# A fused attention and expert kernel: a two-phase first part, and a new order of work in the rounds

**Trace summary.** How to read it: one execution, slowest core, us unless ns; L and a number is a source line. 1 busy time by engine, 2 the same in 40 slices (tenths; PEclk the granted TensorE clock), 3 DMA queues, 4 the chain that set the end, 5 groups by cost and what they waited for, 6 DMA issues and landing times. The chain is left out here.

```text
span 2149.9 us, 44431 instructions
## 1 busy us (share of the span) xinstructions
PE 2042.5 (95%) x17512; PEld 1245.6 (58%) x17512; DVE 1631.8 (76%) x3050; ACT 1542.3 (72%) x3258; POOL 740.6 (34%) x718
## 2 busy tenths in 40 slices
PE   6937799999999999999999999999999999899997
PEld 3524366656565666566655655566656665577454
DVE  5445687787887788777877787878877787666997
ACT  3403477878887887887887778788788788675764
POOL 3057152224231342142321423044214232244766
PEclk9965899999999999999999999999999999999999
DMA  5793320013211331132211321133113311300434
GB/s 178 270 147 24 51 52 18 13 30 53 41 32 42 58 53 37 36 59 48 47 36 33 53 42 50 34 48 53 37 36 59 53 42 36 100 21 16 123 121 152
DMA packets 108721, 130.92 MB, mean 61 GB/s; under 512 B 41106, under 2 KB 84628, under 8 KB 106980
## 3 DMA queue, kind: packets, MB, share of 16 engines
q1 hardware_dynamic: 99428, 108.90, 22.3%
q0 software_dynamic: 9088, 19.22, 3.7%
HBM read 83.97 MB, written 43.59 MB: 59 GB/s over the span
## 5 line engine op out<-in xcount | busy, mean ns | idle before, releaser
L1253 DVE TENSOR_REDUCE part<-bank 128x1 f32<-128x512 f32 (+3 forms) x2304 | 1354.6, 640 | 393.9 <-PE bank L978 298.6
L832 ACT ACTIVATE zone<-bank 128x512 f32<-128x512 f32 (+3 forms) x2304 | 1155.8, 570 | 454.0 <-PE bank L999 283.3
L978 PE MATMUL bank<-k_op,q_op 48*128 48x512 f32 (+3 forms) x2304 | 834.4, 491 | 22.9 <-DMA k_op<-qk_d 15.9
L999 PE MATMUL bank<-q_op,k_op 50*128 50x512 f32 (+3 forms) x2304 | 814.2, 476 | 35.2 <-DMA q_op<-rows 32.6
L1029 PE MATMUL bank<-zone,v_op 128*17 128x512 f32 (+3 forms) x4608 | 572.5, 569 | 3.6 <-ACT zone L832 3.4
L999 PEld LDWEIGHTS bank<-q_op,k_op 50*128 50x128 f32 x2304 | 351.9, 188 | 278.5 <-issue 110.1
L978 PEld LDWEIGHTS bank<-k_op,q_op 48*128 48x128 f32 x2304 | 357.2, 190 | 211.4 <-issue 104.4
L727 POOL TENSOR_TENSOR tanh<-tanh,zone 128x512 f32<-128x512 f32 x160 | 205.2, 1282 | 695.0 <-ACT tanh L853 694.6
L1082 PE MATMUL bank<-slab_xt,w_sb 64*128 64x256 f32 x2560 | 399.7, 382 | 0.1
L1096 PE MATMUL bank<-w_sb,zone 64*128 64x256 f32 x2560 | 386.2, 381 | 3.1 <-DVE part L1253 2.5
L1096 PEld LDWEIGHTS bank<-w_sb,zone 64*128 64x128 f32 x2560 | 286.6, 187 | 35.0 <-issue 9.7
(11 more groups left out here) (126 smaller groups left out, 1246.3 us busy)
## 6 DMA issues: line engine op xcount, KB each, us to landing
qk_d<-zone SPq DMA_DIRECT2D x16, 1024.0 KB, 5.4
q_op<-qk_d SPq DMA_DIRECT2D x48, 256.0 KB, 6.1
k_op<-qk_d SPq DMA_DIRECT2D x48, 256.0 KB, 6.3
y_d<-y_sb SPq DMA_DIRECT2D x40, 256.0 KB, 2.0
w_sb<-in_w SPq DMA_DIRECT2D x32, 256.0 KB
w_sb<-in_w SPq DMA_DIRECT2D x8, 1024.0 KB
zone<-in_x SPq DMA_DIRECT2D x8, 512.0 KB, 8.2
xn_d<-zone SPq DMA_DIRECT2D x8, 512.0 KB, 8.7
```

Of the source, the lines that this page charges most:

```text
L832: s.activation(prob[:, k % P_SLOTS, off:], bank[plan.bank[x]][:, 0:CH - off], ACT.Exp).then_inc(s_done, 1)
L978: last = t.matmul(o[:, 0:w], q_[own, i * P:(i + 1) * P], km[own, j * CH:j * CH + w], start=True, stop=True)
L999: last = t.matmul(o[:, 0:CH - off], k_[own, b * P:(b + 1) * P], q[own, c * CH + off:(c + 1) * CH], start=True, stop=True)
L1253: v.tensor_reduce(part[:, h, i, j:j + 1], bank[plan.bank[x]][:, 0:w], AX.X, ALU.max).then_inc(m_free, 1)
```

**Timings so far.**

| | before |
|---|---|
| time, median of 3 runs (lowest to highest) | 2153.63 us (2153.18 to 2154.70) |
| the profiled execution's own time | 2151.6 us |
| its span | 2149.9 us |
| TensorE busy | 2042.5 us (95%) |
| VectorE busy | 1631.8 us (76%) |
| ScalarE busy | 1542.3 us (72%) |
| GpSimd busy | 740.6 us (34%) |
| mean granted TensorE clock | 0.97 |

**Computes.**

```python
xn = _layernorm(x)                                   # no gain, no bias
# attention on xn: causal, softmax in f32
q, k, v = split(xn @ in_proj_weight.T)               # q / sqrt(16)
attn = softmax(q @ k.T + mask) @ v @ out_proj_weight.T
# mixture of experts on xn
scores = softmax(xn @ wg);  gates, idx = top_k(scores, 2)
gates = gates / clip(sum(gates), EPS)
loc = cumsum(one_hot(idx), 0) - 1 + offsets          # second choices behind all first ones
keep = loc < C;  pos = where(keep, idx * C + loc, E * C)
disp = zeros.at[pos].set(xn)                         # one buffer of C slots per expert
y = silu(disp @ fc1_w.T + fc1_b) @ fc2_w + fc2_b
ffn = layernorm(xn + sum(gates * y[pos])) * ln_gamma + ln_beta
out = x + attn + ffn
```

**Patch.** The three strings are replaced by others of the same letters (same work, other order and banks). The loop over chunks of the first part is unrolled and split. All chunks' norms, transposes and logits come early, the logits in matmuls of their own; q, k, v of chunks 0 and 1 are interleaved with them, and those of chunks 2 to 7 come after, with the routing's steps on VectorE and TensorE between them. The transposed chunks are all kept, in the buffers of the expert weights; the normalized chunk has four buffers instead of two. Round 0's q and k operands are loaded chunk by chunk; the first expert's weights are loaded after the third R of round 0. The scatter waits for the positions only, and the gate factors come after them. In the first and last round VectorE instead of GpSimd does the division's product; the last round loads attention output one chunk at a time, two chunks ahead.

```diff
-    "M0M1M2M3M4M5M6M0M1R2M3M4M5M6M0M1M2M3M4M5M6S0M1S2M3S4S5M6S1M0M2R3M4M6S5M1M0M2VM3S5M4S6M5M1VM0M6S2M3M4S5S1M0M6M2"
+    "M0M1M2M3M4M5M6M0M1M2M3M4R5M6M0M1M2M3M4M5M6M0M1M2M3M4M5R6S0M1S2M3M4S5S0M6S1M5M0M2M3S4M1M6M4S5M0S5M2S3M1M5VS3S6"
...
+QK_BANKS, LOGITS_BANK = (2, 3, 4), 5
...
-        xn = [view(2048 + i * 1024, 1024).rearrange("p (j d) -> p j d", j=TPC) for i in range(2)]
-        xt = [view(4096 + i * 1024, 1024).rearrange("p (c t) -> p c t", c=DC) for i in range(2)]
+        xn = [view(2048 + i * 1024, 1024).rearrange("p (j d) -> p j d", j=TPC) for i in range(4)]
+        xt = [flat[c // 2][:, c % 2 * DC * CH:(c % 2 + 1) * DC * CH].rearrange("p (d t) -> p d t", d=DC) for c in range(NC)]
...
         def _(sp):
+            load_x(0)
+            load_x(1)
             sp.dma_start(wq_sb[:, :, 0:3 * D], wqkv.rearrange("(c p) f -> p c f", p=P)).then_inc(const_dma, 16)
...
+            def load_first(c):
+                sp.wait_ge(split_store[c % 2], 32 * (c // 2 + 1))
+                for g in range(3):
+                    for op, parts, first in ((q_op, Q_PARTS, 0), (k_op, K_PARTS, D)):
+                        for h in range(2):
+                            a, row = HALF * h + g * DH, first + h * DH
+                            sp.dma_start(op[0][a:a + DH, c * CH:(c + 1) * CH].bitcast(F32),
+                                         qk_d[parts[g], row:row + DH, c * CH:(c + 1) * CH]).then_inc(qk_first[c], 16)
...
+            for c in range(2, NC):
+                load_first(c - 1)
+                store_qk(c)
+            load_first(NC - 1)
...
+                    if x == ("R", 2, 0) and r == 0:
+
+                        sp.wait_ge(rounds_ready, 2)
+                        sp.wait_ge(v_done, NT)
+                        for load in loads(0, 0):
+                            load()
...
-            for load in loads(0, 0):
-                load()
...
-            chunks(pool, begin_chunk, pool_chunk, between=ones_rows)
+            deviation(0)
+            deviation(1)
+            deviation(2)
+            wait(rstd_done, 6)
+            ones(0, ones_done)
+            for c in range(3, NC):
+                deviation(c)
...
-            wait(v_free, 2 + NT)
-            wait(low_done, 4 + 4 * NC)
-            ones(1, rounds_ready)
-            v_operand(0, 0)
             wait(pos_ready, 1)
             wait(zero_dma, 32)
...
+            scatter_tokens(0)
+            wait(v_free, 2 + NT)
+            v_operand(0, 0)
+            scatter_tokens(1)
             wait(scatter, 16 * TOPK * NT)
...
+            def pe_logits(c):
+                pe.wait_ge(xt_ready, c + 1)
                 for j in range(TPC):
+                    a = (c * TPC + j) * E
                     for d in range(DC):
+                        last = t.matmul(bank[LOGITS_BANK][:, a:a + E], xt[c][:, d, j * P:(j + 1) * P], wq_sb[:, d, 3 * D:],
+                                        start=d == 0, stop=d == DC - 1, skip_group_check=True)
+                last.then_inc(logits_done, 1)
...
-                        last = t.matmul(bank[6 + j % 2][:, 0:D + E], xt[par][:, d, j * P:(j + 1) * P],
-                                        wq_sb[:, d, 2 * D:], start=d == 0, stop=d == DC - 1)
+                        last = t.matmul(bank[6 + j % 2][:, 0:D], xt[c][:, d, j * P:(j + 1) * P],
+                                        wq_sb[:, d, 2 * D:3 * D], start=d == 0, stop=d == DC - 1)
...
+            pe_turn(0)
+            pe_turn(1)
+            pe_logits(0)
+            pe_logits(1)
+            pe_qkv(0)
+            for c in range(2, 5):
+                pe_turn(c)
+                if c > 2:
+                    pe_logits(c - 1)
+            pe_logits(4)
+            pe_qkv(1)
+            for c in range(5, NC):
+                pe_turn(c)
+                if c > 5:
+                    pe_logits(c - 1)
+            pe_logits(NC - 1)
+            pe_qkv(2)
+            pe_qkv(3)
+            for k in range(TOPK):
+                pe_count(k)
+            for c in range(4, NC):
+                pe_qkv(c)
...
-                if r == 0:
-                    pe.wait_ge(qk_load[0], 192)
...
+                        if r == 0 and not later and i // TPC > loaded:
+                            loaded = i // TPC
+                            pe.wait_ge(qk_first[loaded], 192)
...
+            route_logits()
+            dve_low(2, 0)
+            route_score()
+            dve_low(2, 1)
+            route_best(0)
+            dve_low(2, 2)
+            route_hot(0)
+            dve_low(2, 3)
+            route_without_best()
+            route_best(1)
+            route_hot(1)
+            for w in range(4):
+                dve_low(3, w)
+            route_position()
+            dve_low(4, 0)
+            dve_low(4, 1)
+            route_gate()
```

More of the change, by code:

```diff
@@ L339, in build @@
         r_hotb = view(1280, 256, BF16).rearrange("p (k i e) -> p k i e", k=TOPK, e=E)
[L340 to L346, removed]
+        r_own = view(0, 512).rearrange("p (k i e) -> p k i e", k=TOPK, e=E)
+        r_small = [view(1536 + i * 64, 64).rearrange("p (k i) -> p k i", k=TOPK) for i in range(6)]
+        r_one = [view(1920 + i * 32, 32) for i in range(4)]
+        bao = [rows_g[:, 3, 0], rows_g[:, 3, 1], rows_g[:, 6, 0], rows_g[:, 6, 1], rows_g[:, 7, 0], rows_g[:, 7, 1]] + [
             w2_sb[0][:, i * BT:(i + 1) * BT, :] for i in range(2)]
@@ L360, in build @@
         stat_done, rstd_done, xn_done = sem("stat_done"), sem("rstd_done"), sem("xn_done")
-        xn_store = [sem(f"xn_store{i}") for i in range(2)]
+        xn_store = [sem(f"xn_store{i}") for i in range(4)]
+        logits_done, logits_ready = sem("logits_done"), sem("logits_ready")
+        qk_first = [sem(f"qk_first{c}") for c in range(NC)]
         turned, xt_ready, qk_done, high_done, low_done = (
@@ L365, in build @@
         v_done, v_free = sem("v_done"), sem("v_free")
-        rt_dve, rt_act, rt_hot, rt_pe, pos_ready = (sem(n) for n in ("rt_dve", "rt_act", "rt_hot", "rt_pe", "pos_ready"))
+        rt_dve, rt_act, rt_hot, rt_pe, rt_gate, pos_ready = (
+            sem(n) for n in ("rt_dve", "rt_act", "rt_hot", "rt_pe", "rt_gate", "pos_ready"))
         zero_dma, scatter, slot_load = sem("zero_dma"), sem("scatter"), sem("slot_load")
@@ L381, in build @@
         xb_load, xb_done, xb_store, late_dma = (sem(n) for n in ("xb_load", "xb_done", "xb_store", "late_dma"))
-        ao_load, b_load = [sem(f"ao_load{i}") for i in range(3)], [sem(f"b_load{i}") for i in range(2)]
+        ao_load, b_load = [sem(f"ao_load{i}") for i in range(NC)], [sem(f"b_load{i}") for i in range(2)]
         b_gather, b_xn = [sem(f"b_gather{i}") for i in range(NB)], [sem(f"b_xn{i}") for i in range(2)]
@@ L422, in _, with load_x @@
         def _(sp):
[L423 to L428, removed]
+            def load_x(c):
+                if c >= 2:
+                    sp.wait_ge(xn_done, c - 1)
+                sp.dma_start(x_in[c % 2], x_t[:, c * TPC:(c + 1) * TPC, :]).then_inc(x_dma[c % 2], 16)
+            load_x(0)
+            load_x(1)
             sp.dma_start(wq_sb[:, :, 0:3 * D], wqkv.rearrange("(c p) f -> p c f", p=P)).then_inc(const_dma, 16)
@@ L434, in _, with store_xn, store_qk @@
             sp.dma_start(y_d[E * CAP:, :].rearrange("a (b d) -> (a b) d", b=2), zeros[0:2, :]).then_inc(zero_dma, 16)
-            def store_front(c, par):
+            def store_xn(c):
                 sp.wait_ge(xn_done, c + 1)
-                sp.dma_start(xn_t[:, bass.ds(c * TPC, TPC), :], xn[par]).then_inc(xn_store[par], 16)
-                sp.wait_ge(low_done, 4 * c + 8)
-                for s in range(2):
-                    sp.dma_start(qk_d[s].rearrange("(w p) t -> p w t", p=P)[:, :, bass.ds(c * CH, CH)],
-                                 split[par][:, s]).then_inc(split_store[par], 16)
-            load_x(1, 1)
-            with sp.Fori(0, NC // 2 - 1) as n:
-                for par in range(2):
-                    load_x(2 * n + 2 + par, par, before=2 * n + par + 1)
-                    store_front(2 * n + par, par)
-            for par in range(2):
-                store_front(NC - 2 + par, par)
+                sp.dma_start(xn_t[:, c * TPC:(c + 1) * TPC, :], xn[c % 4]).then_inc(xn_store[c % 4], 16)
+                if c + 2 < NC:
+                    load_x(c + 2)
+            def store_qk(c):
+                sp.wait_ge(low_done, 4 * c + 4)
+                for s in range(2):
+                    sp.dma_start(qk_d[s].rearrange("(w p) t -> p w t", p=P)[:, :, c * CH:(c + 1) * CH],
+                                 split[c % 2][:, s]).then_inc(split_store[c % 2], 16)
+            def load_first(c):
[6 more added lines that the diff above has]
+                                         qk_d[parts[g], row:row + DH, c * CH:(c + 1) * CH]).then_inc(qk_first[c], 16)
+            for c in range(4):
+                store_xn(c)
+            store_qk(0)
+            store_xn(4)
+            store_xn(5)
+            sp.wait_ge(ones_done, 2)
```

(217 more changed lines are left out.)

224 lines of the change are left out of this document (107 added, 117 removed).

**Estimate beforehand.** TensorE was taken to bound the kernel, with gains only where it idles or runs slowly. The terms, 6 + 24 + 17 + 19 + 8 + 6 - 24, gave 56 us saved, so 2098 us, range 2068 to 2128.

**Outcome.** New time over old: 1.0154, so slower.

The changed kernel takes 2185.88 us (median of 4; 2184.26 to 2189.95), against 2153.40 us before (median of 4). The ratio is 1.0154, 95% interval 1.0137 to 1.0170: it is 32.5 us slower.

What follows compares the result with a forecast made beforehand.

Steps and rivals of the forecast that it cites:

- the waits for routing and operand loads, 24 us, go: First part: 7.8 us for the first one-hot and 15.9 us for k and q loads mostly vanish beside later matmuls.
- half of the 32.6 us waited for the rows goes: Round 0: an earlier scatter and later weight loads save 17 us of TensorE's waits for the rows of maxima.
- the clock gives 27 us back: Early stretches after idling: with gaps closed, TensorE's clock recovers, saving 19 us there and some 8 us in neighbouring stretches.
- the first transposes start 6 us earlier: Kernel start: the first normalized chunk no longer waits behind GpSimd's fill of ones; TensorE begins near 10 us, 6 us gained.
- the logits' own matmuls, 24 us: First part: separate logits matmuls repeat weight loads on TensorE's path, 128 x 0.19 us, adding 24 us.
- the last round: Last round: regrouping and earlier loads of attention output may give 6 us.
- The way to the other side: Round 0 collisions, no shorter row waits, low clock, norm chain stalling 10 us: about 2158 us; slower overall given 0.04.
- the three clock terms: Three early stretches at clocks 0.59, 0.50 and 0.72: busy time shrinks by 4.6, 9.4 and 5.5 us, summed as 19 us.

**Why the prediction was wrong.**

2098 us was forecast, a gain of 56 us; the change costs 32.5 us. The main cause of the outcome is that the early scatter of the token numbers now runs beside the stores of the split q and k. With the scatter left out, the changed kernel takes 2130.3 us and the kernel before 2119.4 us: the scatter costs 53 us in the one and 31.5 us in the other, and the difference, 21.5 us (with an interval of some 6 us), is two thirds of the loss. The other third, 11 us, is there without the scatter too; in the profiles of these two kernels the six middle rounds are 13.4 us longer, the first part and round 0 1.6 us longer, and the rest 8.2 us shorter.

- **Step that failed first: the waits for routing and operand loads, 24 us, go.** They do go, but the first scores start at 184.6 us instead of 143.5 us. The forecast weighed the scatter against the rows of maxima only. It did not ask what else an earlier scatter meets: stores of 2 MB per chunk, which took about 7 us alone and 22 to 27 us beside it. GpSimd's own order made it worse: the scatter starts 14 us earlier, but stops for 25.7 us in the middle for the copy of v and ends 11 us later than before. Only two split buffers stand between stores and matmuls, so TensorE waited 7.0 and 14.9 us there. Without the scatter the last four stores take 6.5 to 6.7 us each and the first scores start at 157.3 us, still 14 us later than in the kernel before: ahead of them TensorE is idle 18 us less (23.2 for 41.4 us), but busy 32 us more (134.1 for 102.1 us), with the logits' own matmuls and others at a lower clock. With the short operand loads moved from between the stores to behind them, as long ones, the kernel took 2187.6 us (one run): TensorE's waits at the stores shrank to 1.7 and 5.8 us, and it waited 51.7 us for the loads instead.
- **Step that failed: half of the 32.6 us waited for the rows goes.** It became 38.6 us. The forecast looked for a collision with the weight loads; in fact the rows, ready at 190.7 us, stood in SyncE's queue until 225.5 us behind a store that took 27 us and its twelve loads. Without the scatter the wait is 8.3 us, as SyncE, with 12.5 us a chunk for a store and twelve short loads, still runs behind TensorE's 10.3 us.
- **Step that failed: the clock gives 27 us back.** It rests on closed gaps. TensorE idled 51 us of the 60 us from 160 to 180 and 200 to 240 us, and its granted clock was 0.50 to 0.67 from 160 to 240 us. From 40 to 90 us, where it had been 1.00, it fell to 0.69 behind new gaps of 1.3 to 2.6 us. The q and k matmuls took 67.7 us for 57.8 us; some 6 of these 10 us are chunks 0 to 2, ahead of 94 us, and some 4 us chunks 6 and 7, at the slowed stores.
- **Step that came true and was not kept: the first transposes start 6 us earlier.** They did (9.7 us for 16.4 us), but the lead was lost in the chunks behind: taking the next chunk's statistics ahead of a chunk's norm, with two input buffers, makes one chain of load, statistics and norm, 8.9 us a chunk. With each norm put ahead of the next chunk's statistics the kernel took 2171.8 us, about 13 us less.
- **Term left out: the middle string.** The forecast took the six middle rounds as unchanged. They take 11.9 us more. With the old middle string put back the kernel took 2174.2 us, 12 us less; the profile ties 8 us of it to rounds 2 to 6 and takes 3.2 us back in the last round. Why TensorE takes 1.6 us a round longer on the same instructions is not settled.
- **Right in size, in part by luck: the logits' own matmuls, 24 us.** They took 24.9 us. But the forecast priced each at the 0.19 us of a weight load, and at a granted clock of 1.00 sixteen of them took 1.85 us, 0.12 us each; at 0.50 thirty-two took 6.83 us, 0.21 us each, and the first thirty-two, at 20 us, took as long although the profile shows a clock of 1.00 there. At 0.12 us all 128 would be some 15 us, an estimate from these rows; the slow ones make up the rest.
- **Right: the last round.** 6 us was forecast, and 8.5 us measured, its end included.
- **The way to the other side** that was named, everything colliding in round 0, had the scatter and the chain of norms in it, the latter at 10 us for the 13 us that the other order gives, but not the stores, and its 2158 us was still 28 us too low. (Half of 32.6 us is 16.3 us and not 17, and the three clock terms add up to 19.5 us and not 19; the two nearly cancel.)

Without the scatter, the new first part and round 0 end at 434.8 us and the old at 433.2 us, so even undisturbed the two phases gained nothing there in this form. And the scatter cannot just be moved back: behind the stores it leaves them at 6.5 to 7.2 us, but the first expert then waits 38.9 us for its rows, and the kernel took 2175.3 us. What an earlier scatter in smaller portions, or a third split buffer, would give was not tried.

**What to carry to other kernels.**

When work is moved early to hide it, list what it will run beside, queue by queue, and ask of each neighbour how many buffers stand behind it; here a store of 7 us fitted into the 10 to 12 us of a chunk, and one of 22 us did not. An engine that waits for a store before it issues the next DMA passes a slow store on to everything behind it, however small: here rows that were ready stood 35 us. And a look-ahead in the order of one engine (the next chunk's statistics first) can tie load and compute into one chain where the buffers are as many as the order without it needs; one more input buffer might free it, which was not tried.

**What the runs showed of the hardware.**

The scatter moves almost nothing, yet a store beside it took 22.7 us where it takes 6.7 us without it. DMA queues from 123.2 to 146.2 us in the changed kernel (packets, MB, share of 16 engines): the hardware queue moves 2.17 MB, nearly all of it the store's, the scatter's queue 0.01 MB in 3.9% of the engines' time.

```profile
q1 hardware_dynamic: 1141, 2.17, 60.7%
q0 software_dynamic: 609, 0.01, 3.9%
```

The same stretch as a row of busy times (the last numbers are clock, DMA share, GB/s), 96 GB/s:

```profile
123.20:146.20 23.00, 17.46 (x54) 9.76 (x52) 2.77 (x4) 5.08 (x11) 17.51 (x19) 0.93 0.65 96
```

and the same store without the scatter, 298 GB/s:

```profile
123.40:130.50 7.10, 7.10 (x23) 4.00 (x22) 1.39 (x2) 2.34 (x5) 0.00 (x0) 1.00 0.81 298
```

Its hardware queue there moves 2.10 MB in 80.0% of the engines' time. By these shares, an estimate, the hardware queue's own packets held the 16 engines for 14.0 us (60.7% of 23.0 us) beside the scatter and for 5.7 us (80.0% of 7.1 us) without it; by the DMA shares of 0.65 and 0.81 the engines stood idle for 8.0 and 1.3 us.

So a share of engine time does not price such traffic; the duration of the neighbour does. The Trainium skill, "DMA: Bandwidth & Descriptors", section "Queues, rings and completion order", says that each DMA engine takes turns between the queue rows that have work for it, a packet at a time. The runs agree in so far as the store slows, to 22.7 from 6.7 us, while both queues have work; that the engines take turns by packets, and why the packets take longer, they do not show.
